# A graph network's edge loop: a third column of every 16th group built from the resident table, and ScalarE's chunks on both sides of the relu

**Trace summary.** One profiled execution on the slowest core, in us unless ns is written; L12 is line 12 of the kernel. 1 busy time (PEld: TensorE's weight loads), 2 busy tenths in 40 slices (PEclk: granted clock), 3 DMA queues, 4 the chain that ended last, 5 costly groups with the idle time before them and its releaser, 6 DMA issues. The chain is left out here.

```text
span 3784.7 us, 118320 instructions
## 1 busy us (share of the span) xinstructions
PE 2509.3 (66%) x15435; PEld 2249.9 (59%) x15435; DVE 2225.6 (59%) x11738; ACT 2250.6 (59%) x14122; POOL 2778.5 (73%) x2950
## 2 busy tenths in 40 slices
PE   7877777777777777777735565565565556555655
PEld 7777676776666667667735454454454545444544
DVE  5666666666666666666645555555555555555553
ACT  5556656665566556656545566666656566665662
POOL 4777777777777777777747777777777777777774
PEclk9988888888888888888855565565556555555656
DMA  6444444444444444444432222222222222222221
GB/s 220 124 122 126 117 116 122 120 125 116 119 121 124 116 120 122 126 116 122 126 108 59 61 61 65 63 61 64 64 62 61 64 64 62 64 64 61 61 66 41
DMA packets 191245, 359.38 MB, mean 95 GB/s; under 512 B 62227, under 2 KB 70294, under 8 KB 190117
## 3 DMA queue, kind: packets, MB, share of 16 engines
q0 software_dynamic: 94080, 192.86, 19.9%
q10 hardware_dynamic: 59270, 110.75, 10.1%
q1 hardware_dynamic: 37028, 48.43, 4.0%
HBM read 320.27 MB, written 25.66 MB: 91 GB/s over the span
## 5 line engine op out<-in xcount | busy, mean ns | idle before, releaser
L698 POOL DMA_INDIRECT got<-table,both_idx x2908 | 2744.9, 944 | 951.2 <-issue 850.4
L801 ACT COPY both_cols_t<-table_t 128x1 f32 x11728 | 1247.5, 187 | 601.5 <-issue 579.7
L880 PE MATMUL both_window<-both_hot,got 128*128 128x64 f32 x3128 | 693.4, 399 | 715.9 <-issue 398.5
L880 PEld LDWEIGHTS both_window<-both_hot,got 128*128 128x128 f32 x3128 | 647.1, 306 | 784.2 <-issue 481.3
L801 DVE COPY both_cols_t<-table_t 128x1 f32 x6448 | 769.7, 154 | 441.2 <-issue 438.0
L855 PE MATMUL both_ps_p<-wm,both_eaT 128*128 128x128 f32 x3128 | 512.9, 315 | 0.0
L840 PE MATMUL both_ps_e<-ident,both_ea 128*128 128x128 f32 x1564 | 296.1, 320 | 319.8 <-ACT both_eaT L830 314.2
L880 PE MATMUL both_window<-both_hot,both_msg 128*128 128x64 f32 x3128 | 456.0, 296 | 30.0 <-issue 21.1
L855 PEld LDWEIGHTS both_ps_p<-wm,both_eaT 128*128 128x128 f32 x3128 | 475.7, 231 | 0.0
L880 PEld LDWEIGHTS both_window<-both_hot,both_msg 128*128 128x128 f32 x3128 | 447.1, 220 | 39.5 <-issue 31.2
L908 DVE TENSOR_TENSOR both_msg<-both_ps_p,got 128x512 f32<-128x512 f32 x383 | 257.0, 671 | 343.9 <-DMA got<-table,both_idx 169.3
(11 more groups left out here) (165 smaller groups left out, 2207.1 us busy)
## 6 DMA issues: line engine op xcount, KB each, us to landing
both_ea<-in_edge_attr ACTq DMA_DIRECT2D x390, 256.0 KB
both_single<-table SPq DMA_DIRECT2D x5888, 0.5 KB
got<-table,both_idx POOLq DMA_INDIRECT x2908
xb<-in_x SPq DMA_DIRECT2D x24, 256.0 KB, 7.6
table<-shared SPq DMA_DIRECT2D x24, 256.0 KB, 4.8
both_xb<-in_x SPq DMA_DIRECT2D x24, 256.0 KB
x_dram<-both_x SPq DMA_DIRECT2D x24, 256.0 KB
table<-both_u SPq DMA_DIRECT2D x24, 256.0 KB
```

The lines of the kernel that those rows point to most:

```text
L698: pool.indirect_dma_start(out=got[:, s, j, :], out_offset=None, in_=table, in_offset=bass.IndirectOffsetOnAxis(ap=idx[:, s, j:j + 1], axis ...
L801: copied = act.copy(to, row_of) if eng is act else dve.tensor_copy(to, row_of)
L880: last = pe.matmul(win_sum[k % 2], rows, hot[:, k % 4, j, :], start=(j == 0), stop=(j == J - 1))
```

**Timings so far.**

- time, median of 3: 3787.56 us (3785.54 to 3787.84)
- the profiled execution's own time: 3786.64 us
- its span in the trace: 3784.7 us
- busy: TensorE matmul / VectorE / ScalarE / GpSimd: 66% / 59% / 59% / 73% of the span
- indirect gathers on GpSimd: 2908, 944 ns each
- one-column copies, ScalarE / VectorE, both layers: 11728 of 187 ns / 6448 of 154 ns
- mean granted TensorE clock: 0.712 of full speed

**Task.**

```python
src, dst = (edge_index[0], edge_index[1])
msg_in = jnp.concatenate([x[src], edge_attr], axis=-1)
msg = jax.nn.relu(msg_in @ W_msg + b_msg)
summed = jax.ops.segment_sum(msg, dst, num_segments=n)
counts = jax.ops.segment_sum(jnp.ones((msg.shape[0],), x.dtype), dst, num_segments=n)
mean_msg = summed / jnp.maximum(counts, 1.0)[:, None]
h = jnp.concatenate([x, mean_msg], axis=-1) @ W_upd + b_upd
# layer norm, relu(h + x), layer norm of the sum; then layer 1:
# h = gelu(ln(x)); hW = h @ W_conv; agg = segment_sum(hW[src] * coef, dst); two gelu products; layer norm
```

**Change tried.** COLS[0] goes from 2 to 3: in each own group of layer 0 three of four columns are built from the table in SBUF and one is gathered. The ring of finished columns (`bufs = cols` in layer 0) has 3 places then. DEALT gives 48 chunks for each 16 groups instead of 32: 30 to ScalarE (22 before) and 18 to VectorE (10 before). ScalarE's chunks of a step, which all followed the relu of the group before, are split: the first stands before the relu, the rest after it.

```diff
-COLS = (2, 4)
+COLS = (3, 4)
 OWN_FROM = (1, 0)
 KEEP = 2
-DEALT = ((1, 0), (1, 0), (1, 1), (2, 1), (2, 1), (1, 1), (2, 1), (1, 1), (2, 1), (2, 1), (1, 1), (2, 0), (1, 1), (2, 0), (1, 0), (0, 0))
+DEALT = ((2, 1), (2, 1), (2, 1), (2, 1), (2, 2), (2, 1), (2, 2), (2, 1), (2, 2), (2, 1), (2, 1), (2, 1), (2, 1), (2, 1), (2, 1), (0, 0))
...
-            def fill(eng, i, k):
+            def fill(eng, i, k, parts=slice(None)):
...
-                for n in chunks_at(k % PACE):
-                    if n not in chunks_of(eng):
-                        continue
+                for n in [n for n in chunks_at(k % PACE) if n in chunks_of(eng)][parts]:
...
-                    stages["act"] = stages["act"] + [(0, lambda i, k: fill(act, i, k))]
+                    stages["act"] = stages["act"][:-1] + [(0, lambda i, k: fill(act, i, k, slice(0, 1)))] + stages["act"][-1:] + [
+                        (0, lambda i, k: fill(act, i, k, slice(1, None)))]
                     stages["dve"] = stages["dve"][:2] + [(0, lambda i, k: fill(dve, i, k))] + stages["dve"][2:]
```

**Predicted.** GpSimd's gathers were taken to set layer 0's pace. From 3787.6 us, 28.5 us of gathers came off, giving 3759.1 us; about 2 us given back where node work crowds ScalarE made 3761 us, range 3755 to 3800.

**Outcome.** The edit cost 1.4% of the run time.

The changed kernel took 3839.29 us (median of 4, 3832.39 to 3840.44) against 3787.16 us before (median of 4): a ratio of 1.0135, 95% interval 1.0122 to 1.0148. It is 1.4% slower, where a gain of 0.7% was forecast.

The account below looks back on a forecast made before the run.

Parts of the forecast that it names:

- The gain from the gathers: Layer 0 on GpSimd: one gather fewer in each of 23 own groups, 1.24 us each, 28.5 us off the path.
- Nearly all of the extra work was to be hidden in waits: Layer 0's blocks: the added copies on ScalarE and VectorE fit into existing waits for all but about 4 us.
- The price of VectorE's chunks: Layer 0 on VectorE: 8 added chunks per block, 0.96 us each and some issue, 8 to 11 us a block.
- ScalarE as the engine that the node work crowds: Layer 0 on ScalarE: node work crowds it in some blocks, giving back about 2 us in all.
- The 2 us that the prediction gave back: Layer 0: about 2 us added to 3759.1 us for blocks where the node work crowds ScalarE.
- The chunk before the relu: Layer 0 on ScalarE: one chunk put where the relu waits for VectorE's add, 17.7 of ScalarE's 31.4 us of waits.
- The other side: Layer 0: node-stage waits can't be filled, a block takes about 76.5 us, the kernel about 3813 us; slower, chance 0.24.
- The rival: Layer 0: ScalarE, TensorE and VectorE in turn become the slowest loop, 76.5 instead of 75.4 us a block; slower, chance 0.24.

**Why the prediction was wrong.**

**The main cause.** Building a third column adds 8 chunks of one-column copies to VectorE and 8 to ScalarE in every block of 16 groups, and VectorE had room for most of its share but not for all of it. A block of layer 0 took 76.3 us before, set by GpSimd's gathers; the shorter gathers would have made it 74.9 us, but the loop of ScalarE, TensorE and VectorE needed 78.4 us. With VectorE's added chunks left out of the changed kernel (7 of its 18, in 21 of 23 blocks), layer 0's last gather came at 1876.5 us instead of 1932.6, as early as with the added chunks of both engines left out (1876.0), and the whole took 3766.8 us, ratio 0.9946.

**The gain from the gathers: right.** The forecast was that 23 gathers of 1.24 us, 28.5 us in all, lie on the path that sets the end. With the added copies left out and everything else of the change kept, layer 0's last gather came 28.2 us earlier than before (1904.2 to 1876.0) and the kernel took 0.9928 of the time before. A block was put at 75.4 us; at the 1.25 us that 61 gathers really take each it is 76.3, which changed nothing in the sum.

**Nearly all of the extra work was to be hidden in waits: the step that failed.** The prediction saw about 4 us a block in which the consumers are really ahead of GpSimd and put the rest of the work into other waits, so that the sum held only 2 us for it. The price of the work was right; the waits were not there.

- The price of VectorE's chunks was forecast at 8 to 11 us a block. Its occupied time rose by 9.9 us, 1.2 us a chunk (10.6 us if one wait, once a block, is counted as work, which the profile books mostly as a wait for TensorE before the change and as issue after it). A chunk is 0.96 us busy; two in one step started 1.67 us apart, with 0.71 us of issue ahead of the second, where the kernel loads eight registers. The Trainium skill, page "VectorE: DVE Perf Modes", section "The TRN2 errata — SBUF-src ops pay a fixed extra latency per instruction", says that an operation of VectorE or ScalarE that reads SBUF pays a fixed extra cost for each instruction. The trace agrees as far as it goes: a copy of one element per partition takes 153 ns, where an add of 512 elements (another operation, with one input in PSUM) takes 659 to 670 ns.
- It looked for most of the room on ScalarE. ScalarE's relu waits 147.3 us for VectorE's add between 600 and 1850 us before the change, and after the change it waits 82.6 us. But that is room on ScalarE, and none on VectorE. For VectorE the prediction named only its wait for gathered rows, 5 us a block, and not where the rest of its 8 to 11 us should go.
- VectorE's wait for gathered rows was 7.3 us a block between 600 and 1850 us before the change, and all of it was filled. Its other waits were about 10 us a block, for TensorE's products and sums and the wait that is booked in two ways. Of these only 0.5 us went, and 9.5 us stayed, among them a wait of 4.44 us for TensorE's product after the node work. So 9.9 us of work found 7.8 us of room, and the block grew by the 2.1 us that were left, from 76.3 to 78.4 us. (These parts add up to the block by their definition. That VectorE's chunks are the cause is shown by leaving them out.)

What the added chunks do to TensorE was not separated: its mean granted clock from 600 to 1850 us was 0.79 in the changed kernel, 0.83 before and 0.85 with VectorE's chunks left out, so a part of the longer block may be TensorE's own.

**ScalarE as the engine that the node work crowds: wrong.** The 2 us that the prediction gave back were for ScalarE. With ScalarE's added chunks left out and VectorE's kept, layer 0's last gather was at 1905.5 us: 29.5 us of the loss stay with VectorE's chunks alone. With VectorE's left out and ScalarE's kept nothing stays. Only on top of VectorE's do ScalarE's chunks cost, another 27.1 us; how the two delays add up is not shown. On ScalarE the occupied time rose from 60.2 to 65.0 us a block (its waits for others fell from 264 to 213 us of 1250), under the 7 to 11 us forecast.

**The chunk before the relu: right, and worth more than was thought.** It was to fill part of the relu's wait. Alone, with two columns, it changes nothing (ratio 1.0004, 0.9995 to 1.0014), since GpSimd sets the pace. With three columns and all chunks after the relu the kernel took 3915.6 us, ratio 1.0318 against 1.0135, and layer 0's last gather came 77 us later: in a full loop the order matters that much.

**The other side was named, and too small.** The rival said that the waits of the node stages can't be filled, a block takes 76.5 us and the kernel 3813 us, at a chance of 0.24. That was the mechanism, with 78.4 us to a block. Its 3813 us had no term for layer 1 or for the gap between the layers, which make 23 of the 52 us. The range ended at 3800 us, under the rival's own time.

**What no step had: 15 us in layer 1, whose code did not change.** Its node products took 431 ns each instead of 316 and the mean granted clock from 2600 to 3000 us was 0.53 instead of 0.59. With twelve clears of an unused tile and a barrier put between the layers, about 12 us, and nothing else, layer 1 took 1842.5 us again, with 311 ns and 0.59. With VectorE's added chunks left out, layer 0 was at GpSimd's pace and layer 1 was slow all the same (1851.2 us, 0.54). So a crowded layer 0 does not decide it, while a change at the passage to layer 1 can turn it. The time of the start alone does not: with the added chunks of both engines left out layer 1 began only 0.6 us earlier than with VectorE's left out, and took 1842.3 us. What decides it is open.

**How the three parts add up.** Layer 0 +28.4 us (28.2 gained on the gathers, 56.6 lost to the loop), the gap between the layers +8.1 us, layer 1 +15.2 us. The loss to the loop was 1.5% of the kernel, twice the gain it was to buy. The parts are those of the profiled executions.

**What to carry to other kernels.**

When work is moved off the engine that sets the pace, make the account for each engine that receives it: its occupied time per iteration (iteration less its waits, so with issue and register loads, not the busy share), plus the new work at the price seen between two starts, plus the waits that other stages force on it, against the new pace. An engine's wait for its neighbour shows room on that engine alone. Compare waits by place and not by the name the profile gives them, since one and the same wait can stand under two names. And compare parts of the kernel that the change doesn't touch: they can move too, and a short pause ahead of them tells whether it comes from the work before them.

**What the runs showed of the hardware that was not expected.**

TensorE's clock held the loop of layer 1 in one of two courses for most of the layer. In a block of the kernel before the change the clock was at 2.4 GHz during the four node products; in a block of the slow course they ran at 1.2 GHz, and it rose only behind them. The same product on TensorE's timeline (start us, us), before the change and then after:

```profile
2845.29 1.16 PE L1416 MATMUL both_ps_z<-both_w,both_fT 128*128 128x128 f32 x8
```

```profile
2823.87 2.08 PE L1415 MATMUL both_ps_z<-both_w,both_fT 128*128 128x128 f32 x8
```

1.16 and 2.08 us for eight matmuls are the two levels of the clock, 2.4 and 1.2 GHz. Right behind the four products 16 of the short matmuls that sum the messages took 1.90 us before the change, and 24 of them 5.22 us after it. In the profiles the slow course costs 9 to 15 us of a layer of 1842. The Trainium skill, page "TensorE: Matmul & The Clock Gate", section "Part 1: The HAM clock gate (the "warmup" mystery)", says that TensorE's clock is seen in two states, 1.2 and 2.4 GHz, and that the window in which the chip watches the engine runs freely and does not start anew with the kernel, so that the point of the rise depends on where the first matmul falls. The run with the pause is in line with it and does not prove it: 12 us of shift brought layer 1 from 1857.6 to 1842.5 us. That the slow course lasts is read from three of the eight profiles: in each the mean clock is 0.53 or 0.54 from 2600 to 3000 us, and the node product takes 420 to 431 ns in the mean from 2200 to 3700 us, against 311 to 338 ns in the other five. What keeps it up was not tried.

The ring of slots hid the loss for about a third of the layer. Until 600 us the changed kernel had issued as many gathers as the one before (419 against 418), while its relus were already behind, 112 against 116:

```profile
L834 ACT ACTIVATE both_msg<-both_msg 128x512 f32<-128x512 f32 x116 | 73.1, 630 | 84.1 <-DVE both_msg L908 81.1 <-issue 3.0
```

```profile
L832 ACT ACTIVATE both_msg<-both_msg 128x512 f32<-128x512 f32 x112 | 70.3, 628 | 61.4 <-DVE both_msg L906 60.6
```

A look at the gathers of the first blocks alone would have shown no loss.
